# A graph network's edge pass: one gathered tile in eight becomes column copies multiplied on TensorE

**Profile.** How to read it: one execution, slowest core, us unless ns; L and a number is a source line. 1 busy time by engine, 2 the same in 40 slices (tenths; PEclk the granted TensorE clock), 3 DMA queues, 4 the chain that set the end, 5 groups by cost and what they waited for, 6 DMA issues and landing times.

```text
span 5767.8 us, 123237 instructions
## 1 busy us (share of the span) xinstructions
PE 2939.3 (51%) x15876; PEld 2664.1 (46%) x15877; DVE 2877.5 (50%) x21888; ACT 3011.3 (52%) x26092; POOL 4130.4 (72%) x4416
## 2 busy tenths in 40 slices
PE   4444444444444444444444444585555555555556
PEld 3343334334334344444444444475555555555555
DVE  5555555555555466666666666543333333333333
ACT  3877777777777677777777777621111111111111
POOL 2677777777777477777777777377777777777776
PEclk9655655655656655656666566577777777777877
DMA  2211111111111111111111111043333333333333
GB/s 50 46 30 30 31 30 31 31 31 31 30 30 30 20 29 33 32 32 33 32 32 32 32 32 32 19 129 84 85 87 85 85 85 85 86 85 85 86 85 78
DMA packets 288092, 295.72 MB, mean 51 GB/s; under 512 B 141524, under 2 KB 192866, under 8 KB 286838
## 3 DMA queue, kind: packets, MB, share of 16 engines
q0 software_dynamic: 137568, 192.36, 15.3%
q1 hardware_dynamic: 148492, 95.76, 6.0%
q10 hardware_dynamic: 1168, 0.30, 0.0%
HBM read 263.21 MB, written 24.87 MB: 50 GB/s over the span
## 4 chain that ended last, share of the span: by engine, by line
SPq 40%; issue 27%; POOL 26%; PE 3%; ACT 2%; DVE 1%; DVEq 0%; ACTq 0%; DMA 0%; POOLq 0%
SPq L461 30%; POOL gath L555 26%; SPq L342 7%; PE ps_a L1255 2%; SPq L443 1%; ACT hidden L1061 1%; ACT acc L1055 0%; DVEq L379 0%; PE ps_a L1190 0%; DVE onehot L634 0%; DVE hi_hot L683 0%; ACTq L342 0%; SPq L436 0%; PE ps_z L1190 0%; SPq L484 0%
## 5 line engine op out<-in xcount | busy, mean ns | idle before, releaser
L555 POOL DMA_INDIRECT gath<-conv_table,idx x2736 | 2582.3, 944 | 957.1 <-issue 800.2
L1061 ACT ACTIVATE hidden<-acc 64x4 uint8 x24960 | 2471.6, 187 | 384.2 <-issue 379.6
L1255 PE MATMUL ps_a<-onehot,gath 128*64 128x128 f32 x5472 | 1252.2, 421 | 1848.9 <-DMA b_win<-conv_table 1159.0
L1255 PEld LDWEIGHTS ps_a<-onehot,gath 128*64 128x64 f32 x5472 | 1110.2, 226 | 1910.8 <-issue 1556.5
L555 POOL DMA_INDIRECT gath<-source_table,idx x1563 | 1518.3, 971 | 557.3 <-issue 476.0
L814 DVE TENSOR_REDUCE hidden<-acc 64x4 uint8 x18720 | 1357.1, 167 | 844.5 <-issue 843.7
L1154 ACT ACTIVATE hidden<-hidden 128x1024 f32<-128x1024 f32 x196 | 206.5, 1054 | 1697.4 <-DVE hidden L931 1697.4
L1367 PE MATMUL ps_e<-b_win,onehot_t 128*128 128x128 f32 x3126 | 654.8, 394 | 807.0 <-DVE onehot_t L919 807.0
L1367 PEld LDWEIGHTS ps_e<-b_win,onehot_t 128*128 128x128 f32 x3126 | 606.6, 298 | 843.4 <-issue 468.1
L931 DVE TENSOR_TENSOR hidden<-ps_e,gath 128x1024 f32<-128x1024 f32 x196 | 239.3, 1221 | 1265.2 <-DMA gath<-source_table,idx 1251.5
L762 DVE TENSOR_TENSOR onehot<-ps_a,rel_col 128x1024 f32<-128x1024 f32 x588 | 715.0, 1216 | 112.5 <-issue 104.0
(11 more groups left out here) (131 smaller groups left out, 1185.1 us busy)
## 6 DMA issues: line engine op xcount, KB each, us to landing
b_win<-conv_table SPq DMA_DIRECT2D x6240, 0.2 KB
rel_bc<-relative_targets_bf SPq DMA_DIRECT2D x196, 256.0 KB
gath<-conv_table,idx POOLq DMA_INDIRECT x2736, 2.4
gath<-source_table,idx POOLq DMA_INDIRECT x1563, 2.6
b_win<-target_table SPq DMA_DIRECT2D x196, 64.0 KB
source_table<-onehot_t SPq DMA_DIRECT2D x25, 256.0 KB, 2.3
target_table<-hidden SPq DMA_DIRECT2D x25, 256.0 KB, 2.6
conv_table<-t_sb SPq DMA_DIRECT2D x5, 640.0 KB, 7.6
```

The source lines that it names most:

```text
L555: pool.indirect_dma_start(out=gath[:, s, c, 0:width], out_offset=None, in_=table, in_offset=bass.IndirectOffsetOnAxis(ap=idx[:, s, c:c + 1 ...
L1061: columns = column_steps(act, lambda out, col: act.activation(out, col, ACT.Copy), p, BY_DVE, BY_COLS, cols_by_act)
L1255: last = pe.matmul(ps_a[0:lhs.shape[1], k, 0:W], lhs, onehot[:, k, c, :], start=(c == 0), stop=(c == n - 1))
```

**Timings so far.**

| what | value |
|---|---|
| median of 3 runs | 5766.35 us (5764.51 to 5772.63) |
| the profiled execution | 5769.56 us, span 5767.8 us |
| busy share: GpSimd, ScalarE, TensorE, VectorE | 72%, 52%, 51%, 50% |
| between 4600 and 5200 us (edge pass): GpSimd, TensorE, VectorE, ScalarE busy | 456.20, 337.48, 200.27, 66.78 us |
| between 3400 and 3640 us (second convolution): the same | 176.14, 114.54, 146.15, 187.88 us |
| edge gathers, whole execution | 1563, of 971 ns |

**Reference program.**

```
h = relu(layernorm(x))
e = relu(concat(h[src], h[dst]) @ W1 + b1) @ W2 + b2     # 64+64 -> 128 -> 64, edges and self loops
x = x + segment_sum(e, dst) / counts
```

**Patch.** In slots 0 to 6 of every 8 groups of the edge pass, GpSimd gathers 7 tiles. For the eighth, `h` is kept transposed in `acc`, VectorE copies 48 columns and ScalarE 80 into `edge_cols` (4 buffers, four groups ahead), and TensorE multiplies them by `Wa` into the same accumulation of `ps_e` as the expansion; ScalarE applies the relu to that tile straight from `ps_e`. As `acc` now holds `h`, the sums lie where `x` and `t` were; `x` is stored to DRAM during the second convolution and read back, a chunk of 512 nodes at a time, for the output.

```diff
+EDGE_DVE = 48
+EDGE_AHEAD = 4
+FULL_SLOT = SLOTS - 1
...
+    def has_columns(p, g, s):
+
+        return not (p == "edge" and s == FULL_SLOT) and not (isinstance(g, int) and g >= G - 1)
...
+        def copy_edge_columns(eng, copy, g, s, first, end, copied):
+
+            if not has_columns("edge", g, s):
+                return
+            half = index_half("edge", s)
+            eng.wait_ge(col_idx_loaded[half % 2], (half // 2 + uses(g, s, SLOTS)) * 16 + 16)
+            if not (isinstance(g, int) and g < COL_BUFS):
+                eng.wait_ge(expanded, g - COL_BUFS + 3)
+            eng.sem_inc(any_turn, 1)
+            out = edge_cols[:, s % COL_BUFS, :].bitcast(U8)
+            for e in range(first, end, VALUES):
+                row = edge_idx[0:1, half % 2, s % HALF, e:min(e + VALUES, end)]
+                for j, node in enumerate(load_addresses(eng, row, H_BASE)):
+                    last = copy(out[:, 4 * (e + j):4 * (e + j) + 4], h_bytes[:, bass.ds(node, 4)])
+            last.then_inc(copied, 2 if s + 1 == FULL_SLOT else 1)
...
+            def take_column(out, col):
+                return dve.tensor_reduce(out.unsqueeze(2), col.unsqueeze(2), AX_X, ALU.max)
...
+            def edge_columns(g, s):
+                copy_edge_columns(dve, take_column, g, s, 0, EDGE_DVE, cols_by_dve)
 
             def add_messages(g, s):
-                k, n = s % 2, tiles(g)
+                k, n = s % 2, pool_tiles("edge", g, s)
                 dve.wait_ge(expanded, g + 3)
-                dve.wait_ge(gathered["edge"][s], gathered_count(g, s))
+                dve.wait_ge(gathered["edge"][s], pool_count("edge", g, s))
                 dve.tensor_tensor(hidden[:, k, 0:n, :], ps_e[:, k, 0:n * H].rearrange("p (c f) -> p c f", f=H),
                                   gath[:, s, 0:n, :], ALU.add).then_inc(messages_added, 1)
                 stage_next("edge", g, s)
...
                 if two_ahead:
                     make_onehot("edge", g + 2, s % 2)
                     add_messages(g + 2, (s + 2) % SLOTS)
-
-            def finish(c, k):
+                if not isinstance(g, int) or g + EDGE_AHEAD < G:
+                    edge_columns(g + EDGE_AHEAD, (s + EDGE_AHEAD) % SLOTS)
+
+            def finish(c, k, n=0, stored=None):
+                dve.wait_ge(x_loaded[0], c * 16 + 32 if stored is None else CHUNKS * 16 + 16)
+                dve.wait_ge(out_stored, (c if stored is None else stored) * 16 + 16)
+                dve.tensor_tensor(x_rows[:, n], x_rows[:, n], eb2_bc[:, :].unsqueeze(1).to_broadcast([P, CB, D]),
+                                  ALU.add).then_inc(x_updated, 1)
...
+            def edge_columns(g, s):
+                copy_edge_columns(act, take_column, g, s, EDGE_DVE, P, cols_by_act)
...
             def relu_messages(g, s):
+                k, n = s % 2, pool_tiles("edge", g, s)
                 act.wait_ge(messages_added, g + 2)
-                rows = hidden[:, s % 2, 0:tiles(g), :]
+                if has_columns("edge", g, s):
+                    act.activation(hidden[:, k, COL_TILE, :], ps_e[:, k, COL_TILE * H:], ACT.Relu)
+                rows = hidden[:, k, 0:n, :]
                 act.activation(rows, rows, ACT.Relu).then_inc(hidden_ready, 1)
+                if not isinstance(g, int) or g + EDGE_AHEAD < G:
+                    edge_columns(g + EDGE_AHEAD, (s + EDGE_AHEAD) % SLOTS)
...
                 for c in range(tiles(g)):
+                    by_columns = c == COL_TILE and has_columns("edge", g, s)
                     last = pe.matmul(ps_e[:, k, c * H:(c + 1) * H], onehot_t[:, k, c * P:(c + 1) * P],
-                                     b_win[:, k, :], start=True, stop=True)
+                                     b_win[:, k, :], start=True, stop=not by_columns)
+                if has_columns("edge", g, s):
+                    pe.wait_ge(cols_by_dve, g + 2 * (G - 1) + HALF + 2)
+                    pe.wait_ge(cols_by_act, g + 2 * (G - 1) + HALF + 2)
+                    last = pe.matmul(ps_e[:, k, COL_TILE * H:], edge_cols[:, s % COL_BUFS, :], wab_sb[:, 0, :],
+                                     start=False, stop=True)
                 last.then_inc(expanded, 1)
```

More of the change, by code:

```diff
@@ L36 @@
 BY_COLS = P - BY_SP
+EDGE_DVE = 48
+EDGE_AHEAD = 4
+FULL_SLOT = SLOTS - 1
+OUT_BUFS = 3
 VALUES = 16
@@ L78, in gnn_program @@
     addr_row = nc.dram_tensor("column_addresses", (G, GE), I32, kind="Internal").ap()
+    edge_addr_row = nc.dram_tensor("edge_column_addresses", (G, P), I32, kind="Internal").ap()
+    x_tab = nc.dram_tensor("updated_rows", (NP, D), F32, kind="Internal").ap()
     extra_row = nc.dram_tensor("group_extra_windows", (G,), F32, kind="Internal").ap()
@@ L83, in tiles @@
         return LAST_TILES if isinstance(g, int) and g == G - 1 else GT
-    def has_columns(p, g):
-        return p in CONVS and not (isinstance(g, int) and g >= G - 1)
+    def has_columns(p, g, s):
+        return not (p == "edge" and s == FULL_SLOT) and not (isinstance(g, int) and g >= G - 1)
     def pool_tiles(p, g, s):
-        return COL_TILE if has_columns(p, g) else tiles(g)
+        return COL_TILE if has_columns(p, g, s) else tiles(g)
     def pool_count(p, g, s):
-        each = 16 * (COL_TILE if p in CONVS else GT)
-        return uses(g, s, SLOTS) * each + 16 * pool_tiles(p, g, s)
+        return uses(g, s, SLOTS) * (16 * (COL_TILE if has_columns(p, 0, s) else GT)) + 16 * pool_tiles(p, g, s)
     def column_use(p, g):
@@ L110, in index_half @@
     def index_half(p, s):
-        return CONVS.index(p) * HALVES + s // HALF
+        return PASSES.index(p) * HALVES - HALVES + s // HALF
     def uses(g, s, ring):
@@ L123, in sem @@
             return ctx.enter_context(nc.semaphore(name))
-        x_sb = sb("x_sb", [P, NB, D])
-        t_sb = sb("t_sb", [P, NB, D])
+        xt_sb = sb("xt_sb", [P, 2, NB, D])
+        x_sb, t_sb = xt_sb[:, 0], xt_sb[:, 1]
+        messages = xt_sb[:, :, :, :].rearrange("p k b d -> p (k b d)")
         acc = sb("acc", [P, NP])
@@ L165, in gnn_program @@
         addr_rows = acc[:, 0:RE].bitcast(I32)
+        edge_addr_rows = acc[:, RE:RE + 2 * P].bitcast(I32).rearrange("p (k e) -> p k e", k=2)
+        h_bytes = acc[0:D, :].bitcast(U8)
+        H_BASE = nc.lookup_mloc(acc).addr
         sweep_rel = hidden[:, 1, :, :].rearrange("p c f -> p (c f)")
@@ L175, in gnn_program @@
         ordered = sb("ordered", [1, 1], I32)
-        select = sb("select", [U, WU, P])
+        spare = sb("spare", [P, WU * P])
+        select = spare[0:U, :].rearrange("u (w p) -> u w p", p=P)
+        edge_cols = spare[0:D, 0:COL_BUFS * P].rearrange("d (k e) -> d k e", e=P)
+        x_rows, out_rows = (spare[:, at:at + OUT_BUFS * CB * D].rearrange("p (k b d) -> p k b d", k=OUT_BUFS, d=D)
+                            for at in (COL_BUFS * P, COL_BUFS * P + OUT_BUFS * CB * D))
         deg_stage = sb("deg_stage", [U, 2, HG * WU])
@@ L179, in gnn_program @@
         rel_rows_b = sb("rel_rows_b", [P, RE], BF16)
+        edge_idx = rel_rows_b[0:1, :].bitcast(I32).rearrange("a (h s e) -> a h s e", h=2, s=HALF)
         gmin, gmax, base_f = (sb(n, [P, 2]) for n in ("gmin", "gmax", "base_f"))
@@ L228, in gnn_program @@
         scaled = {p: sem(f"scaled_{p}") for p in CONVS}
-        x_updated, x_biased = sem("x_updated"), sem("x_biased")
+        x_updated, x_stored = sem("x_updated"), sem("x_stored")
         deg_pool_zeroed, deg_staged = sem("deg_pool_zeroed"), sem("deg_staged")
@@ L338, in within, with load_addresses @@
                                       "the table holds windows up to the group's greatest target")
-        def load_addresses(eng, row):
+        def load_addresses(eng, row, base=U_BASE):
             _, values = nc.values_load_multi_w_load_instructions(
-                row, engines=[eng.engine], min_val=U_BASE, max_val=U_BASE + 4 * (N - 1),
+                row, engines=[eng.engine], min_val=base, max_val=base + 4 * (N - 1),
                 skip_runtime_bounds_check_because="sources are nodes, at most N - 1")
-            return [nc.s_assert_within(v - U_BASE, 0, 4 * (N - 1), skip_runtime_bounds_check_because=
+            return [nc.s_assert_within(v - base, 0, 4 * (N - 1), skip_runtime_bounds_check_because=
                                        "sources are nodes, at most N - 1") for v in values]
@@ L366, in step @@
             def step(g, s):
-                if has_columns(p, g + COL_AHEAD):
+                if has_columns(p, g + COL_AHEAD, s):
                     copy_columns(eng, copy, p, g + COL_AHEAD, (s + COL_AHEAD) % SLOTS, first, end, copied)
             return step
+        def copy_edge_columns(eng, copy, g, s, first, end, copied):
[12 more added lines that the diff above has]
+            last.then_inc(copied, 2 if s + 1 == FULL_SLOT else 1)
         def load_bases(eng, g):
@@ L427, in _ @@
             sp.dma_start(addr_row.rearrange("(r k) e -> r (k e)", k=2), addr_rows[0:R, :]).then_inc(rel_stored, 16)
```

(119 more changed lines are left out.)

12 lines of the change are left out of this document (4 added, 8 removed).

**After the run.** Change in run time: +2.7%.

The changed kernel takes 5925.31 us (median of 4 runs, 5917.48 to 5928.74) against 5765.43 us before (4 runs): a ratio of 1.0274, 95% interval 1.0256 to 1.0291. It is slower by 160 us.

The account below looks back on a forecast made before the run. The prediction took a VectorE and TensorE loop, 11.4 us in the mean, to bound the edge pass. 195 groups times 1.25 us more gave about 6010 us; partly hidden register reading lowered it to 5980 us, range 5850 to 6080.

Parts of the forecast that it names:

- the loop: Edge pass, VectorE and TensorE: addition, copies, one-hot, expansion, product and handing over follow one another, 11.9 us in copying steps.
- the gathers no longer set the end: Edge pass, GpSimd: 7.125 gathers a group need 9.04 us, below the mean step of 11.4 us.
- ScalarE stays under the loop: Edge pass: ScalarE's 80 copies take 9.3 us and relus some 1.3, 10.6 us in seven steps of eight.
- The copies: Edge pass, VectorE: 5.6 us from the index copy's end to the last column, before the next one-hot.
- the reading of registers: VectorE, before the first copies: 1.16 us, part of which may run during the addition, taking up to 0.9 us off each loop.
- The expansion's time: Edge pass, TensorE: expansion after the one-hot takes 3.78 us of each copying step.
- the 7.7 of the forecast: Edge pass: the one step of eight that copies nothing and finishes a chunk takes 7.7 us.
- the columns' product: Edge pass, TensorE: one more product after the expansion, about 0.4 us by its share of that.
- 11.4: Edge pass: mean step in us over eight, seven copying steps of 11.9 and one of 7.7.
- 195 equal steps of 1.25 us more each: Edge pass: every one of 195 groups takes 1.25 us longer, for a time of about 6010 us.
- the transition and the output: Before the edge pass and at the kernel's end: together some 10 us more.
- its sum of 6010 us: Whole kernel: full sum of 195 groups times 1.25 us more, before any allowance for hidden register reading.

**Why the prediction was right.**

The forecast was 5980 us, 5850 to 6080, slower with chance 0.82; it took 5925 us. The direction, the mechanism and the range held. The size was too large by 55 us, and the terms erred to both sides, so that part of this closeness is luck.

- **The main cause is the loop, as forecast.** VectorE's 48 column copies stand between the addition of one group and the one-hot that TensorE needs for the next, so copies and expansion cannot overlap, and 10.71 us a step replaces the gathers' 10.18. Over the 183 steps after the thirteenth addition that is 74 of the 159 us. With nothing changed but the order, the one-hot ahead of the copies, the kernel took 5591.6 us in place of 5925.3, below the 5765 to 5771 of the kernel before. With a batch of 16 copies moved from ScalarE to VectorE it took 6252.5 us. The Trainium skill ("TensorE: Matmul & The Clock Gate", "Architectural detail: the array is 16× 32×32, not 1× 128×128") says that VectorE's queue is strictly first in, first out. The trace agrees: the one-hot starts only as the last copy ends, at 4610.97 us behind a batch from 4609.94 of 1.10 us.
- **That the gathers no longer set the end was right.** With the eighth tile gathered again in every group, on top of the copies, the kernel took 5923.6 us in place of 5925.3.
- **That ScalarE stays under the loop was right.** With 79 of its 80 copies a group left out from the fifth group on it took 5925.9 us. Yet ScalarE was the busiest engine of the edge pass, 452 of 600 us. By the Trainium skill ("Perfetto Trace Analysis", "Identifying the Most-Contended Engine") the engine of highest occupancy is the one to work on first; here the measurement says otherwise, since a loop over two less busy engines set the time.
- **The copies were sized too long.** The forecast took 5.6 us from the convolution, where VectorE is idle for 1.16 us before the first copy, and said that up to 0.9 us of it, the reading of registers, might hide behind the addition. In the changed kernel they took 4.86 us in one step (from 4606.18 to 4611.04 us) and 4.64 in the next, with 0.50 and 0.29 us of idle time ahead of the first copy, and 4.87 us in the mean of 49 steps. That it is the addition which covers the reading fits this, but no run shows it apart.
- **The expansion's time was taken as one number, 3.78 us, and it varies with the granted clock.** Its mean was 3.33 us. In the step without copies TensorE had idled only 0.82 us, and the expansion took 2.02 us at a granted clock of 1.00, thus 2.4 GHz; in the step before it, after 4.01 us of idling, 3.79 us at 0.50, thus 1.2 GHz. The step without copies took 5.93 us in place of the 7.7 of the forecast, which gave no working for that number. The timeline of TensorE in the changed kernel, and then the windows of those two stretches (busy us by engine, granted clock, share of the DMA engines, GB/s):

```profile
4583.80 3.79 PE L1473 MATMUL ps_e<-b_win,onehot_t 128*128 128x128 f32 x16 [4.01 <-DVE onehot_t L995]
...
4591.80 2.02 PE L1473 MATMUL ps_e<-b_win,onehot_t 128*128 128x128 f32 x16 [0.82 <-DVE onehot_t L995]
```

```profile
4583.80:4587.59 3.79, 3.79 (x17) 3.57 (x17) 1.27 (x2) 3.56 (x37) 2.88 (x4) 0.50 0.18 52
4591.80:4593.82 2.02, 2.02 (x17) 1.90 (x17) 1.05 (x1) 1.55 (x17) 1.58 (x2) 1.00 0.58 146
```

- **Two small terms were too short:** the columns' product, 0.66 us a group in the mean (32.2 us for 49 groups) where the forecast had 0.4, and a gap of 2.4 to 2.7 us before the one-hot once in eight steps, at the turn of the loop, which it had not counted. Together the mean of eight came out at 10.71 us, not 11.4.

```profile
4635.61 0.75 DVE L995 TENSOR_SCALAR onehot_t<-rel_bc,pidx 128x1024 f32<-128x1024 bf16 x1 [2.41 <-issue]
```

- **The start was sized too small, and hid much of that.** The forecast counted 195 equal steps of 1.25 us more each, and 10 us for the transition and the output; its sum of 6010 us leaves these 10 out and would be 6020 with them, and it then took some 30 off for reading that hides. Measured: 16 us before the first addition, 19 more up to the third, and 47 up to the thirteenth. The stretch up to the thirteenth addition thus lost 82 us, where the forecast has 15 and the 10, and the 183 steps behind it lost 74, where 1.25 us each make 229. Had only one of the two errors been made, the forecast would have missed by more than 55 us.
- **Of that start, the 47 us come from the steps that copy.** Before, eight groups had been gathered ahead, and VectorE went through them in 4.1 to 4.5 us each; now each of those steps takes 9.0 us and more, unless it copies nothing. With ScalarE's copies left out from the fifth group on, they did not shrink (52 us). With the one-hot ahead of the copies 28 of them were left, so 19 are due to the order; in either order a step that copies columns is longer than the 4.5 us that it replaces.
- **The 19 us are mostly ScalarE's copies, which the forecast had not counted here.** Ahead of its first relu of the pass ScalarE copies the 160 columns of the third and fourth group, 16.0 us in all (128 of them in the first row below). TensorE's first sum by target waits for that relu, and VectorE then stands idle for 19.00 us until the sum comes. In the kernel before, no such copies stood there, and it idled 3.00 us. No run moved these copies.

```profile
3859.44 12.83 ACT L1148 ACTIVATE spare<-acc 64x4 uint8 x128 [0.18 <-issue]
...
3876.94 0.29 DVE L849 TENSOR_TENSOR xt_sb<-ps_a,xt_sb 128x128 f32 x1 [19.00 <-PE ps_a L1360]
```

- **The first 16 us lie mostly in the second convolution.** SyncE's queue issues row fetches there one after another and waits for no other engine, and each store of x takes 0.77 us of it, from its start to that of the next entry, once in eight groups. With these stores gathered into one behind the convolution, its last row fetches began 13.5 us earlier, though the whole kernel gained only about 8 us (5917.6), which is within its uncertainty.

**What to carry to other kernels.**

Work that is moved onto an engine with idle time is not free if it stands between two ends of a loop over engines: list one step in order, from an operation to the same one of the next group, and add up what cannot overlap. Idle time that is a wait in the middle of a step can be filled only by work issued after what the other engine waits for; issue that first, and the filler behind it. Where the old bottleneck had buffers filled ahead, count their quick passage at the start too, since a new loop loses it.

**What the runs showed of the hardware.**

- The same 16 matrix products took 3.79 us and 2.02 us within one pass, in neighbouring steps, at granted clocks of 0.50 and 1.00, after 4.01 and 0.82 us of idling. Where the loop was longer, TensorE's part of it was longer, too: 3.56 us a group with 64 copies on VectorE, 3.33 with 48, at mean granted clocks of 0.72 and 0.77 (over 600 us).
- On VectorE a batch of 16 copies at addresses in registers began every 1.62 us: 1.10 us of copying and 0.52 in which it waited for nothing that the profile shows, where the kernel has it read the next 16 addresses. ScalarE ran 80 such copies in 7.92 us with hardly a gap.
- The row transfers of SyncE's queue were 0.49 us apart (64 in 31.6 us). One transfer more in that queue cost the convolution 0.77 us, though it moves only 128 KB. The Trainium skill ("DMA: Bandwidth & Descriptors", "Issuing engines are not separate DMA queues") calls the time that a sequencer takes to initiate a transfer usually small beside the transfer. Here the queue's own work and issuing made up nearly the whole chain of waits of the convolution (3000 to 3600 us); how long a single row takes to move the profile does not give.
- At the turn of the unrolled loop VectorE stood still for 2.4 to 2.7 us, once in eight groups, in this pass. What it does in that time no run here shows.
